# A graph attention layer: the residual rows added on VectorE instead of by a product on TensorE

**Profile.** One profiled execution on the slowest core, in us unless ns is written; L12 is line 12 of the kernel. 1 busy time (PEld: TensorE's weight loads), 2 busy tenths in 40 slices (PEclk: granted clock), 3 DMA queues, 4 the chain that ended last, 5 costly groups with the idle time before them and its releaser, 6 DMA issues.

```text
span 742.5 us, 22145 instructions
## 1 busy us (share of the span) xinstructions
PE 659.2 (89%) x5575; PEld 584.2 (79%) x5575; DVE 598.1 (81%) x2578; ACT 580.8 (78%) x1676; POOL 493.4 (66%) x521
## 2 busy tenths in 40 slices
PE   1026988999999989999989999989999999999986
PEld 1015977988987878888978898877988988888854
DVE  3134667989988978999988989778999999989793
ACT  0015987998888978999969999877999999889632
POOL 3577777777777777777777777765777777772000
PEclk9999997999998998999999999989999999999998
DMA  1445777587776877777767778757777887786233
GB/s 32 67 115 136 175 166 170 121 187 184 179 184 159 186 181 163 177 177 180 177 160 181 179 184 188 183 134 163 190 184 181 185 192 183 175 187 163 71 89 77
DMA packets 211713, 118.14 MB, mean 159 GB/s; under 512 B 86619, under 2 KB 203388, under 8 KB 211568
## 3 DMA queue, kind: packets, MB, share of 16 engines
q1 hardware_dynamic: 194672, 82.96, 45.7%
q0 software_dynamic: 16896, 33.58, 21.4%
HBM read 89.68 MB, written 26.76 MB: 157 GB/s over the span
## 4 chain that ended last, share of the span: by engine, by line
PE 48%; SPq 19%; DMA 11%; issue 8%; DVE 8%; ACT 3%; POOL 2%; ACTq 0%; DVEq 0%; POOLq 0%
PE p_out L1214 10%; PE p_out L1217 9%; PE p_h L1234 9%; SPq L649 7%; PE p_att L1257 6%; PE p_src L1265 4%; DMA xs<-in_x_dram,idx 4%; PE p_att L1252 3%; SPq L646 3%; PE p_node L1270 3%; DMA xn<-in_x_dram 2%; SPq L636 2%; PE p_h L1240 2%; SPq L708 2%; SPq L655 2%
## 5 line engine op out<-in xcount | busy, mean ns | idle before, releaser
L748 POOL DMA_INDIRECT xs<-in_x_dram,idx x500 | 477.7, 955 | 163.8 <-issue 144.7
L1126 ACT ACTIVATE rs<-xs,negmean 128x128 f32<-128x128 f32 x500 | 160.7, 401 | 109.2 <-DVE negmean L879 104.0
L1217 PEld LDWEIGHTS p_out<-v,mask 128*100 128x100 f32 x944 | 121.5, 172 | 65.0 <-issue 64.4
L865 DVE BATCH_NORM_STATS2 moments<-xs 128x6 f32<-128x128 f32 x500 | 133.6, 282 | 43.6 <-DMA xs<-in_x_dram,idx 32.5
L1130 ACT ACTIVATE rn<-xn,negmean 100x128 f32<-100x128 f32 x500 | 158.9, 396 | 0.0
L1234 PE MATMUL p_h<-w_h,rsT 128*128 128x132 f32 x1000 | 143.6, 290 | 9.6 <-ACT efT L1163 9.6
L869 DVE BATCH_NORM_STATS2 moments<-xn 100x6 f32<-100x128 f32 x500 | 121.5, 277 | 35.0 <-DMA xn<-in_x_dram 34.5
L1234 PEld LDWEIGHTS p_h<-w_h,rsT 128*128 128x128 f32 x1000 | 130.9, 202 | 10.2 <-issue 10.2
L1214 PE MATMUL p_out<-xn,ident 100*100 100x512 f32 x236 | 132.0, 642 | 4.7 <-ACT o L1149 4.6
L1217 PE MATMUL p_out<-v,mask 128*100 128x128 f32 x944 | 127.3, 279 | 0.0
L1257 PE MATMUL p_att<-w_tgt,rnT 128*100 128x4 f32 x1000 | 108.3, 231 | 0.0
(11 more groups left out here) (122 smaller groups left out, 756.7 us busy)
## 6 DMA issues: line engine op xcount, KB each, us to landing
xn<-in_x_dram SPq DMA_DIRECT2D x125, 200.0 KB
out_dram<-o SPq DMA_DIRECT2D x125, 200.0 KB
ef<-in_edge_attr_dram SPq DMA_DIRECT2D x500, 32.0 KB
rel_row<-relative_node_scratch SPq DMA_DIRECT2D x125, 100.0 KB
xs<-in_x_dram,idx POOLq DMA_INDIRECT x500
same_as_before_scratch<-hs SPq DMA_DIRECT2D x4, 252.0 KB
flags<-same_as_before_scratch SPq DMA_DIRECT2D x25, 40.3 KB
hs<-in_dst_dram SPq DMA_DIRECT2D x1, 195.3 KB
```

What stands on the lines that cost most here:

```text
L748: gp.indirect_dma_start(out=xs[:, s.at % GB, i, :], out_offset=None, in_=x, in_offset=bass.IndirectOffsetOnAxis(ap=idx[:, b, u:u + 1], axis=0)
L865: nc.vector.bn_stats(flat[:, u, 0, :], xs[:, s.at % GB, i, :]).then_inc(stats_raw, 1)
L1126: last = nc.scalar.activation(rs[:, s.at % SHORT, i, :], xs[:, s.at % GB, i, :], ACT.Relu, scale=2.0, bias=negmean2[:, s.at % SHORT, i, 0:1])
L1217: last = nc.tensor.matmul(sums_bank[0:NT, i, :], mask[:, s.at % SHORT, i, :], v[:, s.at % SHORT, i, :], start=False, stop=i == GU - 1)
```

**Starting point.**

| | value |
|---|---|
| median of 3 runs | 739.81 us (736.03 to 743.42) |
| the profiled execution's own time | 744.2 us |
| its span in the trace | 742.5 us |
| granted TensorE clock, mean | 0.964 |
| TensorE matmul busy | 659.2 us (89%) |
| TensorE weight load busy | 584.2 us (79%) |
| VectorE busy | 598.1 us (81%) |
| ScalarE busy | 580.8 us (78%) |
| GpSimd busy | 493.4 us (66%) |
| the chain that ended last, by engine | PE 48%, SP queue 19%, DMA 11%, issue 8%, DVE 8%, ACT 3% |

**Computes.**

```python
def _L0_gnn_ref(node_features, edge_indices, edge_features, W_node, W_edge, a):
    h = (node_features @ W_node.T).reshape(num_nodes, H, HD)
    e = (edge_features @ W_edge.T).reshape(num_edges, H, HD)
    src, tgt = (edge_indices[0], edge_indices[1])
    h_src = h[src]
    h_tgt = h[tgt]
    att = jnp.sum(jnp.concatenate([h_src, h_tgt, e], axis=-1) * a, axis=-1)
    att = jnp.where(att > 0, att, 0.2 * att)
    m = jnp.maximum(jax.ops.segment_max(att, tgt, num_segments=num_nodes), 0.0)
    ex = jnp.exp(att - m[tgt])
    denom = jax.ops.segment_sum(ex, tgt, num_segments=num_nodes) + (num_edges - deg)[:, None] * jnp.exp(-m)
    w = ex / denom[tgt]
    h_prime = jax.ops.segment_sum(w[:, :, None] * h_src, tgt, num_segments=num_nodes)
    return h_prime.reshape(num_nodes, H * HD)
...
h = jnp.maximum(_layernorm(x, axis=-1), 0.0)
x = x + _L0_gnn_ref(h, jnp.stack([src, dst]), edge_attr_64, W_node, W_edge, a)
```

**Modification.** The product with the unit matrix and ScalarE's copy of the result are taken out. VectorE adds xn to the sums out of PSUM and writes o; it does so in the same step number as the copy did, after that step's statistics and means and ahead of its masks. The load of xn into a buffer now waits for the addition of the step that used it (out_ready) instead of its sums (sums_done), since the addition reads xn. Each of the four products of a step with a mask now starts and stops its own part of the bank. outputs(t + -COPIED) is called in VectorE's step right before small_part(2 * GU).

```diff
--- before.py
+++ after.py
@@ -632,7 +632,7 @@
             def load_nodes(s):
                 b, us = place(s)
 
-                wait(sp, sums_done, s.value(1, 1 - LONG))
+                wait(sp, out_ready, s.value(1, 1 - LONG))
                 sp.dma_start(xn[:, b, us, :],
                              x[bass.ds(s.value(GU * NT), GU * NT), :].rearrange("(u n) d -> n u d", u=GU)
                              ).then_inc(node_loaded[s.at % LONG], 16)
@@ -907,6 +907,15 @@
                                         wcol[:, b, us, :].unsqueeze(3).broadcast_to([P, GU, H, HD]),
                                         ALU.mult).then_inc(v_ready, 1)
 
+            def outputs(s):
+
+                b, us = place(s)
+                dve.wait_ge(sums_done, s.value(1, 1))
+
+                wait(dve, out_stored[s.at % GB], s.turns(GB, 16))
+                nc.vector.tensor_tensor(o[:, s.at % GB, :, :], bank_of_sums(s)[0][0:NT, :, :], xn[:, b, us, :],
+                                        ALU.add).then_inc(out_ready, 1)
+
             def batch_of(s):
                 return (s.at // GB) % BR, s.turns(GB)
 
@@ -1102,6 +1111,8 @@
                 else:
                     for n in range(2 * GU):
                         small_part(n)
+                if within(t + -COPIED):
+                    outputs(t + -COPIED)
                 small_part(2 * GU)
                 if within(t + -WEIGHED):
                     masks(t + -WEIGHED)
@@ -1141,12 +1152,6 @@
                     nc.scalar.activation(ex[:, :], diff[:, :], ACT.Exp).then_inc(ex_ready, 1)
                 if within(t):
                     relu_rows(t)
-                s = t + -COPIED
-                if within(s):
-                    act.wait_ge(sums_done, s.value(1, 1))
-
-                    wait(act, out_stored[s.at % GB], s.turns(GB, 16))
-                    nc.scalar.copy(o[:, s.at % GB, :, :], bank_of_sums(s)[0][0:NT, :, :]).then_inc(out_ready, 1)
                 s = t + -HELD
                 if within(s):
                     b, us = place(s)
@@ -1210,12 +1215,10 @@
                 if s.turn is None and s.at == LAST_SUMS:
 
                     pe.wait_ge(src_T_sb, STEPS)
-                pe.wait_ge(node_loaded[s.at % LONG], s.turns(LONG, 16, 16))
-                nc.tensor.matmul(sums_bank[0:NT, :, :], ident[0:NT, 0:NT], xn[:, b, us, :], start=True, stop=False)
                 pe.wait_ge(v_ready, s.value(1, 1))
                 for i in range(GU):
                     last = nc.tensor.matmul(sums_bank[0:NT, i, :], mask[:, s.at % SHORT, i, :], v[:, s.at % SHORT, i, :],
-                                            start=False, stop=i == GU - 1)
+                                            start=True, stop=True)
                 last.then_inc(sums_done, 1)
 
             def bank_of_h(t):
```

**After the run.** Change in run time: +3.5%.

| | before | after |
|---|---|---|
| median | 738.27 us (736.03 to 743.42, 4 runs) | 764.38 us (763.09 to 767.85, 4 runs) |
| the profiled execution's own time | 744.2 us | 763.09 us |
| its span | 742.5 us | 761.3 us |
| granted TensorE clock, mean | 0.964 | 0.915 |
| TensorE matmul busy | 659.2 us (89%) | 600.1 us (79%) |

The changed kernel is slower: after over before is 1.0351, 95% interval 1.0284 to 1.0418. Some executions take over 1.5% longer than the fastest of their kernel, and every ratio here leaves these out, which the medians do not. The two traces differ by 18.8 us of span and the medians by 26.1 us, since the profiled execution of before was 5.9 us over its median and that of after 1.3 us under its own (18.8 + 5.9 + 1.3 = 26.0). What is read from the two traces therefore accounts for 18.8 us; the rest is spread between executions.

What follows compares the result with a forecast made beforehand. The prediction took VectorE's work plus remaining idle time, 5.39 us a step against 5.16, to bound the changed kernel. From 739.8 us, plus 25 in the steady steps, minus 7 in the drain, it got 758; it named 757, range 734 to 776.

Steps and rivals of the forecast that it cites:

- VectorE becomes the limit: Steady stretch: VectorE's 4.57 us of work a step plus 0.67 makes 5.24 us, already more than the old 5.16 us step.
- TensorE's freed time is worth little: Steady stretch: TensorE's step falls to about 3.95 us, but four gathers allow none under 4.98; at best 0.18 us gained.
- The price of the addition: VectorE, each step: one addition of 100x512 takes 0.67 us, judged from the weighting's 0.674 us.
- The idle time that stays: VectorE, steady stretch: much idle time may vanish as back pressure; an estimated 0.15 us a step stays.
- the three kinds named: VectorE's remaining idle time: pauses at loop turns, some waits for TensorE's results, node rows requested only after the addition; 0.15 us together.
- the step was to grow by 0.23 us over 108 steps: Steady stretch: a step takes 5.39 us against 5.16, which adds 25 us.
- The drain was to give back 7 us: Drain, where steps have only masks, products and results: TensorE's shorter step gives back some 7 us.
- the range: Whole kernel: 734 to 776 us around the predicted 757 us.
- The strongest way to the other side: Addition fits VectorE's idle time, step falls to the gathers' 4.98 us, drain gives 7: 713 us; chance of faster 0.13.

**Why the prediction was right, and where its terms were off.**

The main cause: the addition moved work from an engine that was 98% busy but hardly worth relieving to one that had too little room for it, and VectorE became the limit. The kernel before with the same addition put beside its old product and copy, with nothing relieved on TensorE, took 762.7 us, as the changed kernel did (764.38). With the product taken off TensorE and nothing added to VectorE it took 731.11 us instead of 738.38. So the product's relief is worth 7 us and the addition on top of it costs 33 (ScalarE's copy was still there in that kernel). With the addition made twice in the changed kernel it took 845.46 us: the second one cost nearly its whole length.

- VectorE becomes the limit: right. It was busy 436.56 us of a 490 us stretch before and 473.62 after, and in that stretch it stopped waiting for transfers of node rows (20 us of waits before, none after). ScalarE and TensorE wait for it instead.
- TensorE's freed time is worth little, because GpSimd's four gathers of rows in each step allow no step under 4.98 us: right, and more so than predicted. With the product gone alone, the gathers and their issue filled 483.4 of 490 us; before the change they already filled 478.2. The prediction put up to 0.18 us a step there, from a step of 5.16 us; the gathers of the kernel before went at (672.6 - 37.6)/499 x 4 = 5.09 us a step, first to last, only 0.11 us above the 4.98, and those of the kernel without the product at (668.9 - 37.4)/499 x 4 = 5.06.
- The price of the addition, 0.67 us a step from the neighbouring row with 512 elements: the record says 0.68, but in a full row of instructions the records overlap, and VectorE's busy time grew by 0.56 us a step. This term was some 0.1 us a step too large: 0.68 us is the length of one record, not what the instruction adds to a full engine. The Trainium skill, page "VectorE: DVE Perf Modes", section on the TRN2 errata, gives (N + 151)/0.96 ns for a float32 addition of two tensors, an estimate of 691 ns for N = 512; the trace, with 681 ns and one operand in PSUM, agrees to 1.5%.
- The idle time that stays, 0.15 us a step: about right in size. From 150 to 650 us VectorE was busy 483.55 us, so 500 - 483.55 = 16.4 us were idle over 94 steps, 0.17 us. Of the three kinds named, the pauses at the turns of the loop came, 11.6 us in three. Waits for results of TensorE were about 1 us, and the loads of node rows, requested later than before, were waited for by no instruction there.
- Together the step was to grow by 0.23 us over 108 steps, 25 us. From the first to the last statistics the traces show 660.5 us after (43.9 to 704.4) against 642.1 before (44.9 to 687.0), 18.4 us or 0.17 us a step. The 107 steps from the first statistics of step 17 to those of step 124 (counted from 0), before and after:

```profile
132.20:685.50 553.30, 541.13 (x4724) 480.77 (x4724) 494.67 (x2156) 492.77 (x1431) 405.90 (x425) 0.97 0.75 176
131.30:702.90 571.60, 492.90 (x4508) 477.21 (x4507) 554.09 (x2261) 442.18 (x1326) 408.84 (x425) 0.93 0.72 171
```

  A step went from 553.30/107 = 5.17 to 571.60/107 = 5.34 us; VectorE's part of it (the third figure with a count) from 4.62 to 5.18. The prediction had 5.16 and 5.39, and VectorE's work at 4.57 and 5.24: the price of the addition was too large by 0.11 and the work before too small by 0.05.
- The drain was to give back 7 us: wrong. From the start of the last statistics to the end it took 55.5 us before (687.0 to 742.5) and 56.9 after (704.4 to 761.3). The relief is real, 46.4 us with the product gone alone (679.5 to 725.9), but each step of the drain has an addition too, and the prediction charged them to the steady steps only. In the last part of the three kernels (before, product out alone, after), busy time of each engine:

```profile
690.00:742.50 52.50, 44.00 (x313) 33.28 (x312) 33.27 (x91) 18.46 (x40) 0.00 (x0) 0.94 0.30 73
```

```profile
682.00:725.90 43.90, 29.41 (x267) 28.12 (x265) 33.43 (x94) 18.36 (x41) 0.00 (x0) 0.90 0.37 96
```

```profile
708.00:761.30 53.30, 31.95 (x251) 29.03 (x249) 43.29 (x108) 7.44 (x20) 0.00 (x0) 0.78 0.29 70
```

TensorE (first figure with a count) falls from 44.00 to 29.41 us when the product goes, and the drain shortens; then VectorE (third) rises from 33.43 to 43.29 us, and the drain is as long as it was. VectorE's idle time is nearly the same in the last two, 10.5 and 10.0 us. The granted clock is lower in the last one too (0.78 against 0.90); what that cost in the drain no run separates, but VectorE's waits for TensorE ahead of its additions there are 3.0 us.

The two errors, the step's growth too large and the drain's gain that did not come, cancel against the traces by luck: 25 - 7 = 18 us predicted, 18.4 + 1.4 - 1.0 = 18.8 us found, where the 1.0 is the earlier start of the statistics. The medians moved by 26.1 us, and the 764.38 us lie inside the range, above the 757 us named. Nearly all of the rest is that the profiled execution of before was 5.9 us over its median and that of after 1.3 us under its own, which a sum worked out from the trace of before does not see. The strongest way to the other side, that the addition would fit VectorE's idle time, failed on the size: before, 490 - 436.56 = 53.4 us of 490 were idle, 0.56 us of a 5.16 us step, which is just the addition's 0.56; it fits only with no pause at all, and then leaves the step where it was.

**What to carry to other kernels.**

Read an engine's share against the next limit before relieving it: TensorE was 98% busy, yet the gathers on GpSimd were within 2.5% of full, and taking out products that kept TensorE busy for 132 us was worth 7 us. Work moved to another engine is paid by that engine's room in the same stretch: list busy time plus the new work for each engine, and for each part of the program, the drain as well as the steady part. When an engine fills up its waits vanish and everyone else's grow, and the added instruction itself can have a small share of the chain (2% here, 10% with the addition moved to the end of VectorE's step, at about the same time); its price shows by adding it without the relief, or twice.

**What the runs showed of the hardware that was not expected.**

The granted clock of TensorE fell where it had less to do: 0.97 in the steady stretch before, 0.93 after, and 0.92 with the product gone alone, which was the fastest of all. With the addition put beside the old product and copy it stayed at 0.97, and the kernel was as slow as the changed one. So in the steady stretch, with another engine full, the lower clock cost no time that shows. In the drain of the kernel after it shows in single rows (start, duration):

```profile
726.85 0.40 PE L1299 MATMUL p_att<-ident,wrow 80*128 80x80 f32 x1 [4.82 <-DVE wrow L1067]
...
727.62 2.01 PE L1220 MATMUL p_out<-v,mask 128*100 128x128 f32 x8
729.42 1.81 PE L1220 MATMUL p_src<-v,mask 128*100 128x128 f32 x8
729.66 0.69 DVE L916 TENSOR_TENSOR o<-p_out,xn 100x512 f32<-100x512 f32 x1 [1.19 <-PE p_out L1220]
...
733.30 1.04 PE L1220 MATMUL p_out<-v,mask 128*100 128x128 f32 x8
```

After 4.82 us of idle time the same eight products took 2.01 us that take 1.04 further down, nearly the ratio of the two levels of the clock (1.2 and 2.4 GHz): the granted clock was 0.50 from 727.5 to 731 us and 0.97 from 733 to 734.5. There VectorE did wait for TensorE, 1.19 us ahead of the addition that followed; over the whole span such waits are 4.5 us.
